# Attention: probabilities times V as fp32r products for two query tiles, transposes ahead of scores

### Which function is being tuned?

```python
q = rope((x @ Wq.T).reshape(b, s, 16, 128)); k = rope((x @ Wk.T).reshape(b, s, 4, 128))
v = (x @ Wv.T).reshape(b, s, 4, 128)
k, v = jnp.repeat(k, 4, axis=2), jnp.repeat(v, 4, axis=2)
scores = jnp.einsum('bhqd,bhkd->bhqk', q, k) * 128 ** -0.5
scores = jnp.where(iq >= ik - 128, scores, -jnp.inf)
attn = jax.nn.softmax(scores, axis=-1)
out = jnp.einsum('bhqk,bhkd->bhqd', attn, v)
return out.transpose(0, 2, 1, 3).reshape(b, s, 16 * 128) @ Wo.T
```

### What does the change do?

Probabilities and V are each split into a high fp32r part (rounded by ScalarE) and a low part (the difference, by VectorE), and their product becomes three fp32r products per tile of keys (high-high, high-low, low-high). A product now covers two query tiles (`PT = 2`, 256 columns) in place of four, so there are four per head where there were two. Every transposed bank goes through both engines: ScalarE rounds it, then VectorE subtracts; a bank is free again after the subtraction. In a unit step, TensorE issues the transposes (unit u-2) before the scores (unit u+1), and VectorE subtracts the banks of unit u-2 before it takes the maximum of unit u+1; ScalarE keeps banks before exponentials. Output copies are 256 columns wide. V has one buffer for the loaded values and two for the parts. Items (projections, products, output projections) are placed in other units.

```diff
-        pT = [mem.sb(f"pT{g}", [P, QT, BANK]) for g in range(NG)]
+        pT = [[mem.sb(f"pT{g}{part}", [P, QT, PT * P], F32R) for part in range(2)] for g in range(2)]
...
-                            q0 = max(0, j - WIN // P - c * GT) * P
-                            last = nc.tensor.matmul(out[:, q0:], V[b][:, j, :], pT[c][:, j, q0:],
-                                                    start=(j == 0), stop=(j == nb - 1))
+                            q0 = max(0, j - WIN // P - c * PT) * P
+                            for n, (vp, pp) in enumerate(split_products((V, pT[c % 2]))):
+                                last = nc.tensor.matmul(out[:, q0:PT * P], vp[:, j, :], pp[:, j, q0:],
+                                                        start=(j == 0 and n == 0), stop=(j == nb - 1 and n == 2))
...
                 def transposes(it, b, u):
                     wait(pe, probs_done, it * NU + u + 1)
...
-                            wait(pe, half_copied[q % 2], it * (NHALF // 2) + q // 2)
+                            wait(pe, half_split, it * NHALF + q - 1)
...
                 def one_round(it, b):
                     for u in range(NU):
                         after, before = unit_after(it, b, u), unit_before(it, b, u)
+                        if before:
+                            transposes(*before)
                         if after:
                             scores(*after)
-                        if before:
-                            transposes(*before)
...
             @block.vector
+                def rest_halves(it, u):
+                    for q, (v, j0, j1) in enumerate(halves):
+                        if v == u:
+                            (hi, lo), src = transposed_half(q)
+                            wait(dve, half_rounded, it * NHALF + q + 1)
+                            nc.vector.tensor_tensor(lo, src, hi, ALU.subtract).then_inc(half_split, 1)
...
                         invert(it, u)
+                        if before:
+                            rest_halves(before[0], before[2])
                         if after:
                             row_max(*after)
-                        if before:
-                            copy_halves(dve, before[0], before[2], 0)
...
             @block.scalar
+                def round_halves(it, u):
+                    for q, (v, j0, j1) in enumerate(halves):
+                        if v == u:
+                            h, i = units[u]
+                            g = i // PT
+                            wait(act, half_done, it * NHALF + q + 1)
...
+                            (hi, _), src = transposed_half(q)
+                            nc.scalar.activation(hi, src, ACT.Copy).then_inc(half_rounded, 1)
...
-                            copy_halves(act, before[0], before[2], 1)
+                            round_halves(before[0], before[2])
                         if after:
                             exps(*after)
...
-                    nc.scalar.activation(oT[:, h, c * BANK:(c + 1) * BANK], bank[parity(it, x)][:, :],
+                    nc.scalar.activation(oT[:, h, c * PT * P:(c + 1) * PT * P], bank[parity(it, x)][:, 0:PT * P],
                                          ACT.Copy).then_inc(o_copied, 1)
```

More of the change, by code:

```diff
@@ L262 @@
 QKCOLS = (HG + 1) * DH
+PT = 2
+NPG = QT // PT
 def attention_stage(nc, x_sb, xT, ident, loaded, wqk_d, wo_d, values_d):
@@ L288, in halves_through @@
         return sum(1 for v, _, _ in halves if v <= u) if u >= 0 else halves_through(u + NU) - NHALF
-    first_items = [(kind, 1, 0, c) for kind in "kq" for c in range(NG)]
-    last_items = [("o", -1, HG - 1, 1)] + [("w", -1, 0, c) for c in range(QT // 2)]
+    first_items = [("k", 1, 0, 0), ("q", 1, 0, 0), ("k", 1, 0, 1), ("q", 1, 0, 1)]
+    last_items = [("o", -1, HG - 1, 2), ("w", -1, 0, 1), ("o", -1, HG - 1, 3), ("w", -1, 0, 2), ("w", -1, 0, 3)]
     def projected(u):
@@ L296, in projected @@
         if h == HG - 1:
-            return first_items[i - 1:i] if i >= 1 else []
-        at_ = (1, GT + 1) if h == 0 else (2, 4)
+            return dict(zip((1, 3, 4, 5), ([x] for x in first_items))).get(i, [])
+        at_ = {0: (4, 7), HG - 2: (3, 5)}.get(h, (3, 7))
         return [("q", 0, h + 1, at_.index(i))] if i in at_ else []
@@ L302, in multiplied @@
         h, i = units[u]
[L303 to L310, removed]
+        own = {4: [("o", 0, h, 0)], 6: [("o", 0, h, 1)]}
+        if h:
+            own.update({0: [("o", 0, h - 1, 2)], 2: [("o", 0, h - 1, 3)]})
+        else:
+            own.update({0: last_items[0:1], 1: last_items[1:2], 2: last_items[2:3], 3: last_items[3:4], 5: last_items[4:5]})
+        if h == HG - 1:
+            own[7] = [("w", 0, 0, 0)]
+        return own.get(i, [])
     items = [x for u in range(NU) for x in projected(u) + multiplied(u)]
@@ L322, in attention_stage @@
     number = {item: n for n, item in enumerate(stream)}
-    NR, NO, NW = 2 + HG * NG, HG * NG, QT // 2
+    NR, NO, NW = 2 + HG * NG, HG * NPG, NPG
     NMASK = HG * (QT - 1)
@@ L336, in place_of_product @@
     def place_of_product(it, h, c):
-        return place(it + 1, last_items[0]) if (h, c) == (HG - 1, 1) else place(it, ("o", 0, h, c))
+        return place(it + 1, ("o", -1, h, c)) if h == HG - 1 and c >= 2 else place(it, ("o", 0, h, c))
     def rope_number(owner, kind, h, c):
-        return owner * NR + (c if kind == "k" else 2 + h * NG + c)
+        return owner * NR + (2 * c if kind == "k" else 1 + 2 * c if h == 0 else 2 + h * NG + c)
     with ExitStack() as ctx:
@@ L346, in attention_stage @@
         kT, qT = [[[mem.sb(f"{n}{i}{j}", [P, S], F32R) for j in range(2)] for i in range(2)] for n in ("kT", "qT")]
-        V = [mem.sb(f"V{i}", [P, QT, DH]) for i in range(2)]
+        V_in = wv_in[:, :, :].rearrange("p k n -> p (k n)").rearrange("p (j d) -> p j d", d=DH)
+        V = [mem.sb(f"V{part}", [P, QT, DH], F32R) for part in range(2)]
         raw = [mem.sb(f"raw{i}", [P, BANK]) for i in range(2)]
@@ L365, in attention_stage @@
         values_out = [mem.sem(f"values_out{half}") for half in range(2)]
-        v_in = [mem.sem(f"v_in{b}") for b in range(B)]
+        v_in, v_rounded, v_split = mem.sem("v_in"), mem.sem("v_rounded"), mem.sem("v_split")
         item_done = mem.sem("item_done")
@@ L373, in attention_stage @@
         turned, rounded, w_rounded, w_split = (mem.sem(n) for n in ("turned", "rounded", "w_rounded", "w_split"))
-        half_copied = [mem.sem(f"half_copied{i}") for i in range(2)]
+        half_rounded, half_split = mem.sem("half_rounded"), mem.sem("half_split")
         def by_rounds(eng, one_round):
@@ L418, in load_values @@
                 def load_values(g, b):
-                    sp.dma_start(V[b][:, :, :], values_d[b, bass.ds(g, 1), :, :, :].rearrange("a p j d -> (a p) j d"))\
-                        .then_inc(v_in[b], 16)
+                    sp.dma_start(V_in[:, :, :], values_d[b, bass.ds(g, 1), :, :, :].rearrange("a p j d -> (a p) j d"))\
+                        .then_inc(v_in, 16)
                 for b in range(B):
@@ L430, in _ @@
                         sp.wait_ge(values_out[half], (b + 1) * 16 * KVH)
-                    load_values(0, b)
+                    if b == 0:
+                        load_values(0, 0)
                 with sp.Fori(1, KVH) as g:
@@ L434, in _ @@
                     load_qk(g)
-                    sp.wait_ge(item_done, place(g * B - 1, last_items[0]) + 1)
+                    sp.wait_ge(v_split, g * B - 1)
+                    load_values(g - 1, 1)
+                    sp.wait_ge(v_split, g * B)
                     load_values(g, 0)
-                    sp.wait_ge(item_done, place(g * B, last_items[0]) + 1)
-                    load_values(g, 1)
                     sp.wait_ge(item_done, place(g * B, ("w", -1, 0, NW - 1)) + 1)
                     load_wo(g)
+                sp.wait_ge(v_split, KVH * B - 1)
+                load_values(KVH - 1, 1)
             @block.tensor
@@ L453, in bank_free @@
                     elif kind == "o":
-                        wait(pe, o_copied, owner * NO + h * NG + c + 1)
+                        wait(pe, o_copied, owner * NO + h * NPG + c + 1)
                     else:
@@ L475, in item @@
                     elif kind == "o":
[L476 to L480, removed]
+                        wait(pe, half_split, owner * NHALF + halves_through(h * QT + c * PT + PT - 1))
+                        wait(pe, v_split, owner + 1)
+                        nb = keys_of(c * PT + PT - 1) // P
                         for j in range(nb):
-                            q0 = max(0, j - WIN // P - c * GT) * P
-                            last = nc.tensor.matmul(out[:, q0:], V[b][:, j, :], pT[c][:, j, q0:],
-                                                    start=(j == 0), stop=(j == nb - 1))
+                            q0 = max(0, j - WIN // P - c * PT) * P
+                            for n, (vp, pp) in enumerate(split_products((V, pT[c % 2]))):
```

(50 more changed lines are left out.)

### Where does the old version spend its time?

How to read it: one execution, slowest core, us unless ns; L and a number is a source line. 1 busy time by engine, 2 the same in 40 slices (tenths; PEclk the granted TensorE clock), 3 DMA queues, 4 the chain that set the end, 5 groups by cost and what they waited for, 6 DMA issues and landing times. The chain is left out here.

```text
span 3296.5 us, 50055 instructions
## 1 busy us (share of the span) xinstructions
PE 2782.7 (84%) x16112; PEld 2206.1 (67%) x16112; DVE 2200.8 (67%) x3777; ACT 1649.5 (50%) x3284; POOL 1356.7 (41%) x1263
## 2 busy tenths in 40 slices
PE   6988998999889719991479999999999972888898
PEld 5666766666667519991358888888888851555598
DVE  5666556566665327664579999999999968333354
ACT  4434444344343204440357877777777741334443
POOL 3545556556464230003126666666666642000100
PEclk9999999999999859995689999999999985999899
DMA  4000000000000132322322333333333221222222
GB/s 145 1 7 6 17 8 1 22 7 1 13 1 1 50 127 97 113 69 62 98 72 98 122 113 107 117 116 104 120 110 110 94 87 38 64 65 71 82 102 90
DMA packets 168553, 224.63 MB, mean 68 GB/s; under 512 B 12384, under 2 KB 137312, under 8 KB 163424
## 3 DMA queue, kind: packets, MB, share of 16 engines
q1 hardware_dynamic: 165216, 213.02, 19.5%
q0 software_dynamic: 3072, 8.39, 0.8%
HBM read 178.38 MB, written 42.99 MB: 67 GB/s over the span
## 5 line engine op out<-in xcount | busy, mean ns | idle before, releaser
L759 POOL TENSOR_TENSOR attn_probs<-attn_probs,attn_rinv 128x1024 f32<-128x1024 f32 (+6 forms) x256 | 355.7, 1396 | 312.7 <-DVE attn_rinv L609 303.5
L687 ACT ACTIVATE attn_probs<-attn_score,attn_nmax 128x1024 f32<-128x1024 f32 (+6 forms) x256 | 213.7, 835 | 242.0 <-DVE attn_nmax L604 235.6
L502 PE MATMUL attn_score<-attn_kT,attn_qT 128*128 128x512 f32 (+3 forms) x1248 | 309.7, 377 | 15.8 <-ACT attn_probs L687 15.4
L483 PE MATMUL attn_bank<-attn_pT,attn_V 128*128 128x512 f32 (+3 forms) x832 | 318.2, 534 | 0.9 <-ACT attn_pT L564 0.9
L751 POOL TENSOR_TENSOR attn_rs<-attn_raw,attn_in_rope 64x512 f32<-64x512 f32 x160 | 238.9, 1493 | 191.2 <-ACT attn_raw L664 184.9
L1826 ACT ACTIVATE ssm_decay<-ssm_decay,ssm_tab 128x128 f32<-128x128 f32 x1024 | 312.2, 392 | 0.0
L512 PE MATMUL attn_tbank<-main_ident,attn_probs 128*128 128x128 f32 x1376 | 206.5, 284 | 85.1 <-DVE attn_pT L562 67.7
L483 PEld LDWEIGHTS attn_bank<-attn_pT,attn_V 128*128 128x128 f32 x832 | 159.8, 196 | 151.8 <-issue 131.2
L502 PEld LDWEIGHTS attn_score<-attn_kT,attn_qT 128*128 128x128 f32 x1248 | 217.9, 191 | 54.2 <-issue 10.5
L1743 PE MATMUL ssm_ybank<-ssm_wout,ssm_yg 128*128 128x256 f32 x1024 | 245.5, 383 | 2.5 <-issue 2.5
L512 PEld LDWEIGHTS attn_tbank<-main_ident,attn_probs 128*128 128x128 f32 x1376 | 161.5, 145 | 124.0 <-issue 52.7
(11 more groups left out here) (283 smaller groups left out, 6214.1 us busy)
## 6 DMA issues: line engine op xcount, KB each, us to landing
ssm_decay<-sums_rows SPq DMA_DIRECT2D x128, 512.0 KB, 3.7
ssm_eacb<-decay_rows SPq DMA_DIRECT2D x224, 128.0 KB, 3.1
ffn_w_in<-moe_w_dram SPq DMA_DIRECT2D x16, 1024.0 KB, 6.1
logit_rows<-soft_logits SPq DMA_DIRECT2D x32, 512.0 KB, 3.2
comb_logits<-logit_rows SPq DMA_DIRECT2D x16, 1024.0 KB, 4.8
moe_in<-disp_zeros SPq DMA_DIRECT2D x4, 1280.0 KB, 8.5
ffn_rows<-moe_in SPq DMA_DIRECT2D x8, 640.0 KB, 7.1
moe_out<-ffn_result SPq DMA_DIRECT2D x8, 640.0 KB, 6.4
```

The lines of the kernel that those rows point to most:

```text
L483: last = nc.tensor.matmul(out[:, q0:], V[b][:, j, :], pT[c][:, j, q0:], start=(j == 0), stop=(j == nb - 1))
L502: last = nc.tensor.matmul(score[u % 2][:, c0:c1], qp[:, i * P:(i + 1) * P], kp[:, c0:c1], start=(n == 0), stop=(n == 2))
L687: nc.scalar.activation(probs[u % NP][:, 0:keys_of(i)], score[u % 2][:, 0:keys_of(i)], ACT.Exp, bias=nmax[:, u % NP:u % NP + 1], scale=1.0, ...
L759: nc.gpsimd.tensor_tensor(row, row, rinv[:, u % NP:u % NP + 1].broadcast_to([P, keys_of(i)]), ALU.mult)\
```

### How fast was the old version?

| | us |
| --- | --- |
| median of 3 runs | 3294.28 (3290.23 to 3297.55) |
| the profiled execution, its own time | 3298.29 |
| its span in the trace | 3296.5 |
| stretch 500 to 700: busy PE / DVE / ACT / POOL | 177.68 / 124.39 / 91.31 / 118.20 |
| L483 probabilities times V, PE, x832: busy | 318.2 |
| L512 transposes, PE, x1376: busy, idle before | 206.5, 85.1 (67.7 of it for the VectorE copy L562) |
| L618 VectorE, bank plus rows, 128x512: mean of one | 0.687 |
| L699 ScalarE, copy of an attention output, 128x512: mean of one | 0.595 |
| L672 ScalarE, rounding of turned queries, 128x512: mean of one | 0.629 |

### What was predicted before the run?

The prediction took a loop through ScalarE and VectorE to bound the attention: 4.1 to 4.2 us plus 0.1 to 0.2, so 256 units at 4.27 instead of 4.10 us cost about 45 us: 3340 us, range 3240 to 3410.

### Faster or slower?

New time over old: 1.0324, so slower.

The changed kernel takes 3403.01 us (median of 4 runs, 3396.65 to 3408.4) where the kernel before took 3294.16 on the same chip: a ratio of 1.0324, 95% interval 1.0309 to 1.0339, or 109 us more. The profiled execution spans 3394.9 us.

What follows compares the result with a forecast made beforehand.

Steps and rivals of the forecast that it cites:

- TensorE gets relief: Product of probabilities and V: 512 columns take 0.7 us as fp32r instead of 0.86 in fp32, some 55 us over 8 rounds.
- The new order closes a loop through ScalarE and VectorE: Attention unit: rounding before exponentials, subtraction before the maximum those need, next rounding behind the exponentials, so all run in series.
- The bare sum of the loop: One unit's rounding, subtractions, mask, maximum, exponentials, read-out, other copies and 0.2 us handing over, less overlap: 4.1 to 4.2 us.
- Rope steps and waits for products: Rope steps on VectorE and waits for products, added to the loop's sum: an estimated 0.1 to 0.2 us a unit.
- The way to the other side: Handing over and read-outs hide, other copies fall into waits; TensorE's 55 us and part of its waits are won: about 3235 us.

### Why the prediction had the direction and the cause, and missed the size

The prediction was 3340 us, 45 us slower; the kernel became 109 us slower (3403 us, just inside the range of 3240 to 3410). The main cause is VectorE's new order: its subtractions of transposed banks stand ahead of its maximum, and with every bank going through ScalarE first this order costs 130 us. By the steps of the prediction:

- *TensorE gets relief, an estimated 55 us, that becomes idle time.* Borne out in kind, too large in size. The products' loads follow each other every 0.125 us, close to the 0.12 put in, but TensorE's busy time in these products fell only from 318.2 to 302.7 us. With both orders put back and the fp32r products, the split and the items' new places kept, the kernel took 3276.7 us, 18 us under the kernel before: that is the gain of all three together, and no run took the products alone. In the changed kernel the relief became idle time, as forecast, so its size did not enter the time.
- *The new order closes a loop through ScalarE and VectorE.* This is the main cause, and it was shown: VectorE's subtractions ahead of its maximum put exponentials, ScalarE's other copies, rounding, subtraction and maximum in series, 4.51 us in a turn where a unit took 4.07. In the kernel with fp32r products, this order alone made 3276.7 into 3406.3 us, 130 us; TensorE's order on top of it changed nothing (3403.0). Putting VectorE's order back alone gave 3330.3 us.
- *The bare sum of the loop, 4.1 to 4.2 us.* Its operations measured close to what was put in: exponentials with read-out 0.93 us (0.94 put in), first rounding and subtractions 1.58 (1.51), mask and maximum with the hand-over 1.20 (1.12 without it), ScalarE's other copies 0.60 (0.5). The measured turn less the waits of the next step is 4.1 us.
- *Rope steps and waits for products add 0.1 to 0.2 us.* This step failed: the term measured 0.40 us in a unit. Between the read-out and the first rounding of a bank ScalarE has its other copies, and among them the rounding of turned queries and keys, which waited 74.5 us in all (0.29 us in a unit) for VectorE's rope sums; the copies of attention outputs waited 28.7 us (0.11) for products. So the unit was forecast 0.17 us longer and became 0.42 longer. With these roundings moved one unit later, the kernel took 3311.7 us: 91 us back, 0.37 us in a unit, as 59 us of waits and the roundings' own 0.19 us in a unit left the ring. In the kernel before ScalarE waited no less for these sums (76.2 + 15.3 us); what is new is that they stand in the ring. With VectorE's maximum put back first, the same move gave only 12 us by the medians, with intervals that overlap.
- *Where those waits come from* was no part of the prediction. In the changed kernel, 44 of 76 rope sums began while GpSimd's normalization of probabilities was under way and took 1.95 us in the mean, the other 32 took 0.69 us. At most 54 of the 74.5 us can be put down to this lengthening (for each wait, no more than what its sum took beyond 0.69 us); no run took it away.
- *The way to the other side, a loop looser than its sum, 3235 us.* It didn't happen: between the subtractions, the mask and the maximum, and the next exponentials the mean gaps are about zero (-0.08 and 0.04 us).

One thing the prediction left out: each order has a price even without the split. In the kernel before, VectorE's order alone cost 40 us, with VectorE waiting 81.8 us at copies for transposes while its waits for scores fell from 147.7 to 44.9 us, and TensorE's order alone cost 141 us. So the 130 us that VectorE's order costs with split banks are 90 more than with whole ones.

### What carries over to other kernels?

Before an instruction is put ahead of another in an in-order queue, walk the ring that this closes: start at one instruction, add up everything that must happen until its next turn, and compare that with the time of a turn now. Count also the instructions that merely stand in the queue between two members of the ring, and what those wait for: a wait that cost little beside the path can cost its whole length inside the ring. A split that sends a buffer through two engines in turn wants an order that asks the second engine only after its urgent work is done: that, with TensorE's scores first as well, brought 3403.0 down to 3276.7 us here. Slack of one unit between the two engines might do as well; no run tried it.

### What did the runs show of the hardware?

- VectorE's sum of two SBUF tiles (rope, L588, 128x512) took 1421 ns in the mean, and no single one took that: in 70 to 1190 us of the changed kernel 32 took 0.69 us each, as the one at 519.04, which began ahead of GpSimd's next instruction (519.16). The other 44 began while GpSimd normalized probabilities, and ended 0.55 us after GpSimd's instruction, at 1.95 us in the mean. So did this one, from 487.82 to 490.20, with ScalarE's rounding waiting for it (start, duration, engine, line):

```profile
...
487.51 2.14 POOL L793 TENSOR_TENSOR attn_probs<-attn_probs,attn_rinv 128x1024 f32<-128x1024 f32 x1 [0.16 <-POOL attn_rs L785]
487.82 2.38 DVE L588 TENSOR_TENSOR attn_rc<-attn_rc,attn_rs 128x512 f32<-128x512 f32 x1
...
490.23 0.63 ACT L702 ACTIVATE attn_qT<-attn_rc 128x512 fp32r<-128x512 f32 x1 [2.00 <-DVE attn_rc L588]
...
```

The subtraction with one operand from PSUM (L567) took 0.58 us in the mean where it began beside a GpSimd instruction and 0.61 where it did not (widths 128 to 512). The Trainium skill, page "SBUF — State Buffer", section "Summary: rules for kernel authors", says that of a VectorE instruction with two SBUF inputs and a GpSimd one that reads SBUF, the second to issue waits until the first has finished. The trace agrees in the 44 and the 32 sums, though no run here took GpSimd's work away. In the kernel before, 32 of 75 such sums were lengthened, to 2.05 us in the mean.
- TensorE ran at a lower mean granted clock in the changed kernel: as a share of full speed 0.97 before in 100 to 1080 us (883.84 us busy), 0.93 after (809.01), and 0.97 again with both orders put back (876.90). Its busy time alone doesn't order these: with TensorE's order alone in the kernel before, 798.62 us busy went with 0.95. The loop, which makes TensorE wait, is the likely reason in the changed kernel; no run shows a cost of the clock by itself.
